# Output stage of a Mamba block with a quantised gated MLP: the down product in three bf16 parts, block by block, and the transposes of y in two pairs

**Profiler page.** The page is one execution under the profiler, slowest core; times in us unless marked ns, Lnnn a source line. Parts: engine busy times, 40 slices in busy tenths (PEclk is TensorE's granted clock), DMA queues, the critical chain, the costliest instruction groups (busy, mean ns, idle before and its releaser), DMA issues. The chain is left out here.

```text
span 6067.2 us, 147986 instructions
## 1 busy us (share of the span) xinstructions
PE 5249.1 (87%) x37915; PEld 2525.2 (42%) x38396; DVE 5520.7 (91%) x3491; ACT 3368.2 (56%) x7982; POOL 2596.0 (43%) x6848
## 2 busy tenths in 40 slices
PE   2898848888888998888988888988888988879998
PEld 1333323444444444444444444444444444436665
DVE  8799968999999999999999999999999999964433
ACT  1676645666666666666666666666666666631111
POOL 4244454444444444444444444444444444420000
PEclk9988869999999999999999999999999999989999
DMA  4788872222222222222222222222222222233232
GB/s 147 277 295 300 292 262 58 53 54 53 53 55 52 54 55 52 54 55 52 55 55 52 54 54 53 55 53 53 55 52 54 55 52 54 55 100 108 95 106 66
DMA packets 1105505, 547.14 MB, mean 90 GB/s; under 512 B 753744, under 2 KB 1015056, under 8 KB 1105056
## 3 DMA queue, kind: packets, MB, share of 16 engines
q1 hardware_dynamic: 1093776, 533.89, 32.6%
q10 hardware_dynamic: 11664, 12.52, 0.6%
HBM read 296.83 MB, written 249.82 MB: 90 GB/s over the span
## 5 line engine op out<-in xcount | busy, mean ns | idle before, releaser
L971 DVE TENSOR_TENSOR_SCAN s_h<-s_decay,s_ubank 128x1024 f32<-128x1024 f32 x2048 | 4460.8, 2297 | 34.5 <-ACT s_ubank L936 33.0
L923 ACT ACTIVATE s_decay<-s_abank 128x512 f32<-128x512 f32 x4096 | 2210.4, 595 | 2.1 <-PE s_abank L861 1.1
L846 PE MATMUL s_ybank<-s_h,s_window 128*8 128x256 f32 x16416 | 1947.9, 602 | 1.9 <-DVE s_h L971 1.9
L887 PE MATMUL s_ubank<-s_x,s_w 128*128 128x256 bf16 x8192 | 1245.8, 275 | 453.2 <-DVE s_h L971 375.6
L1008 POOL TENSOR_TENSOR s_carry<-s_decay,s_h 128x64 f32<-128x64 f32 x2032 | 881.1, 434 | 1750.4 <-ACT s_decay L923 1575.2
L936 ACT ACTIVATE s_ubank<-s_seed 128x64 f32<-128x64 f32 x2048 | 478.2, 233 | 1709.0 <-PE s_ubank L887 1344.5
L861 PE MATMUL s_abank<-s_x,s_a 128*128 128x256 bf16 x8192 | 1254.5, 274 | 53.6 <-DMA s_w<-scratch_b_rows 50.7
L887 PEld LDWEIGHTS s_ubank<-s_x,s_w 128*128 128x128 bf16 x8192 | 675.7, 98 | 1198.0 <-DVE s_h L971 1098.3
L861 PEld LDWEIGHTS s_abank<-s_x,s_a 128*128 128x128 bf16 x8192 | 758.4, 98 | 215.8 <-issue 51.0
L1012 POOL TENSOR_TENSOR s_seed<-s_carry,s_first 128x64 f32<-128x64 f32 x2048 | 657.9, 321 | 164.5 <-ACT s_first L929 4.1
L846 PEld LDWEIGHTS s_ybank<-s_h,s_window 128*8 128x8 f32 x16416 | 377.0, 97 | 839.3 <-issue 730.3
(11 more groups left out here) (123 smaller groups left out, 3196.9 us busy)
## 6 DMA issues: line engine op xcount, KB each, us to landing
s_x<-scratch_u_rows SPq DMA_DIRECT2D x4096, 32.0 KB
scratch_u_rows<-p_u_turn SPq DMA_DIRECT2D x90, 1024.0 KB, 6.4
scratch_delta_rows<-p_dparts SPq DMA_DIRECT2D x136, 512.0 KB, 5.7
s_x<-scratch_delta_rows SPq DMA_DIRECT2D x1024, 64.0 KB, 2.7
scratch_y<-s_y SPq DMA_DIRECT2D x1036, 16.0 KB
scratch_sz<-p_sz SPq DMA_DIRECT2D x16, 1024.0 KB, 5.8
scratch_u<-p_u SPq DMA_DIRECT2D x16, 1024.0 KB, 7.3
s_w<-scratch_b_rows SPq DMA_DIRECT2D x256, 64.0 KB, 2.4
```

What stands on the lines that cost most here:

```text
L846: last = nc.tensor.matmul(y_bank[32 * ct:32 * ct + WIN, 1 - x, :], window[:, of, (at + t) * WIN:(at + t + 1) * WIN], H[:, 1 - x, :, t], st ...
L887: last = nc.tensor.matmul(dst.rearrange("p q (a t) -> p a q t", t=2), w2[:, g, 4 * s + 2 * x + e, :], x2[:, s, :, 2 * x + e, q:q + 32, :], ...
L923: nc.scalar.activation(dst.rearrange("p x q t -> p q x t"), a_bank[:, b].rearrange("p j r (x t) -> p (j r) x t", x=2), ACT.Exp).then_inc(e ...
L971: nc.vector.tensor_tensor_scan(H[:, x, PT * p:PT * p + PT, :].rearrange("p q t -> p (q t)"), decay[:, x * (1 + c % 2), p].rearrange("p q t ...
```

**Timings so far.**

| What | Value |
|---|---|
| time, median of 3 | 6069.9 us |
| the profiled execution's own time, and its span | 6068.98 us, 6067.2 us |
| busy over the span: PE, DVE, ACT, POOL | 87%, 91%, 56%, 43% |
| DVE scan, L971 | 4460.8 us busy |
| gate and up products, L1186 (x1120 recorded) | 250.8 us busy |
| down product, L1196, 128x256 f32 (x768) | 170.0 us busy, 10.6 us idle before it |
| silu, L1230, 128x512 (x96) | 57.3 us busy, mean 597 ns |
| hid, L1289, 128x512, on DVE (5500 to 6067 us) | mean 688 ns |

**Reference program.**

```python
# x: 4 x 2048 x 256; d_inner 512, state 64; HIDDEN = 768
y = jnp.transpose(ys, (1, 0, 2)) + u * D      # ys: result of the scan
y = y * jax.nn.silu(z)
out = residual + y @ W_out
x = x + out                                   # x1 in the kernel
h0 = _layernorm(x)
gate = jnp.einsum('bsd,hd->bsh', h0, w_gate * (1 / 127))
up = jnp.einsum('bsd,hd->bsh', h0, w_up * (1 / 127))
h = jax.nn.silu(gate) * up
x = x + jnp.einsum('bsh,dh->bsd', h, w_down * (1 / 127))
```

**Change tried.** The f32 copy of the down weights goes; they stay bf16. Each block of `hid` is split in three bf16 parts: ScalarE rounds it (part 0), VectorE takes the rest in place, ScalarE rounds the rest (part 1), VectorE writes what is left (part 2). The down product runs block by block over the hidden rows (m outermost), each block waiting for its own parts; its token groups 0 and 2 go to `ob`, 1 and 3 to a bank pair of `gu`. The final addition is split in two accordingly. The order of a tile on each engine is written out in `step`: the transposes of y come in two pairs with gate/up block 0 between them, and the gating of y in the same two pairs; on VectorE block 3 of `hid` comes between the moments and the normalised x.

```diff
-        wd_bf = sb("o_wd_bf", [P, MH, DM], BF16)
-        wd = sb("o_wd", [P, MH, DM])
+        wd = sb("o_wd", [P, MH, DM], BF16)
...
+        hparts = sb("o_hparts", [P, 3, MH, TW], BF16)
...
-                else:
-                    pe.wait_ge(hid_done, i * 6 + 12)
-
-                    pe.wait_ge(x1_done, NT + 1 if last_tile else i + 3)
-                    for g in range(SUB):
-                        for m in range(MH):
-                            last = nc.tensor.matmul(ob[:, g, :], hid[:, m, g * P:(g + 1) * P], wd[:, m, :],
-                                                    start=(m == 0), stop=(m == MH - 1))
-                    last.then_inc(down_ready, 1)
-
-            over_tiles(pe, first, second)
...
+            def turn_y(i, blocks):
+                if 0 in blocks:
                     pe.wait_ge(y_loaded, i * 16 + 16)
+                for m in blocks:
+                    if m < 2:
+                        pe.wait_ge(xrest_done, i * 2 + m + 1)
+                    else:
+                        pe.wait_ge(y_taken, i * 4 + m + 3)
+                    for g in range(SUB):
+                        last = nc.tensor.transpose(tr[:, m % 2, g * P:(g + 1) * P], y[:, g, m * P:(m + 1) * P], ident[:, :])
+                    last.then_inc(tr_ready, 1)
+
+            def project(i):
+                pe.wait_ge(gated, i * 4 + 8)
+                pe.wait_ge(out_done, i * 2 + 2)
+                pe.wait_ge(x1_done, i + 1)
+                for g in range(SUB):
                     for m in range(MI):
+                        last = nc.tensor.matmul(ob[:, g, :], yg[:, m, g * P:(g + 1) * P], w_out[:, m, :],
+                                                start=(m == 0), stop=(m == MI - 1))
+                last.then_inc(proj_ready, 1)
+
+            def turn_x(i):
+                pe.wait_ge(xf_done, i * 4 + 4)
+                pe.wait_ge(y_taken, i * 4 + 8)
+                for kk in range(KD):
                     for g in range(SUB):
+                        last = nc.tensor.transpose(tr[:, kk, g * P:(g + 1) * P],
+                                                   xf[:, g, kk * P:(kk + 1) * P], ident[:, :])
+                    last.then_inc(tr_ready, 1)
+
+            def gate_up(i, m):
+                if m == 0:
+                    pe.wait_ge(xpart3, i * 2 + 2)
+                pe.wait_ge(hid_done, i * 6 + m + 5)
+                if m == 1:
+                    pe.wait_ge(out_done, i * 2 + 4)
+                for r in range(2):
+                    for n in range(3 * KD):
+                        kk, part = n // 3, n % 3
+                        last = nc.tensor.matmul(gu[:, m % 2, r, :], wgu[:, r, kk, m * P:(m + 1) * P],
+                                                xparts[:, part, kk, :], start=(n == 0), stop=(n == 3 * KD - 1))
+                last.then_inc(gu_ready, 1)
+
+            def down(i, more):
+                pe.wait_ge(x1_done, i + 3 if more else NT + 1)
+                for m in range(MH):
+                    pe.wait_ge(h3_done, i * MH + m + 1)
+                    for g in (0, 2, 1, 3):
+                        if m == 0 and g == 1:
+                            pe.wait_ge(hid_done, i * MH + 12)
+                        to = gu[:, 1, g // 2, 0:DM] if g % 2 else ob[:, g, :]
+                        for part in range(3):
+                            last = nc.tensor.matmul(to, hparts[:, part, m, g * P:(g + 1) * P], wd[:, m, :],
+                                                    start=(m == 0 and part == 0), stop=(m == MH - 1 and part == 2))
+                last.then_inc(down_ready, 1)
+
+            def opening():
+                turn_y(0, (0, 1, 2, 3))
+                project(0)
+                turn_x(0)
+
+            def step(i, s, more):
+                if more:
+                    turn_y(i + 1, (0, 1))
+                gate_up(i, 0)
+                if more:
+                    turn_y(i + 1, (2, 3))
+                gate_up(i, 1)
+                gate_up(i, 2)
+                if more:
+                    project(i + 1)
+                for m in range(3, MH):
+                    gate_up(i, m)
+                if more:
+                    turn_x(i + 1)
+                down(i, more)
+
+            over_tiles(pe, opening, step)
...
+            def parts_of_x(i):
                 act.wait_ge(gu_ready, i * MH + MH)
                 for kk in range(KD):
                     act.wait_ge(tr_ready, i * 6 + 9 + kk)
                     nc.scalar.activation(xparts[:, 0, kk, :], tr[:, kk, :], ACT.Identity).then_inc(xpart1, 1)
+
+            def second_parts_of_x(i):
                 for kk in range(KD):
                     act.wait_ge(xrest_done, i * 2 + 3 + kk)
                     nc.scalar.activation(xparts[:, 1, kk, :], xrest[:, kk, :], ACT.Identity).then_inc(xpart2, 1)
 
+            def slot(i, m):
+                if m < MH:
                     act.wait_ge(gu_ready, i * MH + MH + m + 1)
                     act.wait_ge(hid_done, i * MH + m + 5)
                     nc.scalar.activation(sg[:, m % 2, :], gu[:, m % 2, 0, :], ACT.Silu,
                                          scale=WSCALE).then_inc(silu_done, 1)
+                if 1 <= m <= MH:
+                    if m == 1:
+                        act.wait_ge(down_ready, i + 1)
+                    act.wait_ge(hid_done, i * MH + MH + m)
+                    nc.scalar.activation(hparts[:, 0, m - 1, :], hid[:, m - 1, :], ACT.Identity).then_inc(h1_done, 1)
+                if m >= 2:
+                    act.wait_ge(hrest_done, i * MH + m - 1)
+                    nc.scalar.activation(hparts[:, 1, m - 2, :], hid[:, m - 2, :], ACT.Identity).then_inc(h2_done, 1)
+
+            def opening():
+                parts_of_x(0)
+                second_parts_of_x(0)
+
+            def step(i, s, more):
+                for m in range(MH):
+                    slot(i, m)
+                if more:
+                    parts_of_x(i + 1)
+                slot(i, MH)
+                if more:
+                    second_parts_of_x(i + 1)
+                slot(i, MH + 1)
+
+            over_tiles(act, opening, step)
...
-            nc.vector.tensor_copy(wd[:, :, :], wd_bf[:, :, :]).then_inc(w_wide, 1)
...
+            def skip(i, blocks):
+                if 0 in blocks:
                     dve.wait_ge(u_loaded, i * 16 + 16)
                     dve.wait_ge(sz_loaded, i * 16 + 16)
                     dve.wait_ge(proj_ready, i + 1)
+                for m in blocks:
+                    dve.wait_ge(tr_ready, i * 6 + 5 + m)
+                    nc.vector.scalar_tensor_tensor(out=yg[:, m, :], in0=u[:, m, :], scalar=dskip[:, m:m + 1],
+                                                   in1=tr[:, m % 2, :], op0=ALU.mult,
+                                                   op1=ALU.add).then_inc(y_taken, 1)
+
+            def gate(i, blocks):
+                for m in blocks:
+                    dve.wait_ge(y_taken, i * 4 + 5 + m)
+                    nc.vector.tensor_tensor(yg[:, m, :], yg[:, m, :], sz[:, m, :], ALU.mult).then_inc(gated, 1)
+
+            def moments(i, s):
+                dve.wait_ge(res_loaded, i * 16 + 16)
+                dve.wait_ge(proj_ready, i + 2)
+                nc.vector.tensor_tensor(x1[:, s], ob[:, :, :], res[:, :, :], ALU.add).then_inc(x1_done, 1)
+                dve.wait_ge(x1_done, i + 2)
+                for g in range(SUB):
+                    nc.vector.bn_stats(stats[:, g, :], x1[:, s, g, :]).then_inc(stats_done, 1)
+                dve.wait_ge(stats_done, i * 4 + 4)
+                nc.vector.memset(spare[:, 0:1], 0.0)
+                for g in range(SUB):
+                    nc.vector.bn_aggr(mv[:, g, :], stats[:, g, :]).then_inc(mv_done, 1)
+                dve.wait_ge(mv_done, i * 4 + 4)
+                nc.vector.tensor_scalar(veps[:, :], mv[:, :, 1], EPS, None, ALU.add).then_inc(veps_done, 1)
+
+            def normed(i, s):
+                dve.wait_ge(rstd_done, i + 1)
+                dve.wait_ge(tr_ready, i * 6 + 4)
+                for g in range(SUB):
+                    nc.vector.tensor_scalar(xf[:, g, :], x1[:, s, g, :], mv[:, g, 0:1], rstd[:, g:g + 1],
+                                            ALU.subtract, ALU.mult).then_inc(xf_done, 1)
+
+            def rest_of_x(i):
+                for kk in range(KD):
+                    dve.wait_ge(xpart1, i * 2 + 1 + kk)
+                    nc.vector.tensor_tensor(xrest[:, kk, :], tr[:, kk, :], xparts[:, 0, kk, :],
+                                            ALU.subtract).then_inc(xrest_done, 1)
+
+            def slot(i, m):
+                if m < MH:
+                    dve.wait_ge(silu_done, i * MH + m + 1)
+                    nc.vector.scalar_tensor_tensor(out=hid[:, m, :], in0=gu[:, m % 2, 1, :], scalar=WSCALE,
+                                                   in1=sg[:, m % 2, :], op0=ALU.mult, op1=ALU.mult).then_inc(hid_done, 1)
+                if 1 <= m <= MH:
+                    dve.wait_ge(h1_done, i * MH + m)
```

(108 more changed lines are left out.)

**Predicted.** TensorE was taken to set the output stage's pace: 2.6 + 2.4 - 0.3 = 4.7 us for each of 15 tiles, 71 us, plus 2.6 us (last tile) and 1.5 us (copy), together 75 us; predicted 5994 us, range 5978 to 6016.

**Outcome.** The kernel now needs 1.6% less time.

The changed kernel takes 5969.75 us (median of 5 runs, 5968.86 to 5970.02) against 6069.9 us. The ratio is 0.9835, 95% interval 0.9822 to 0.9849: 100 us faster, where 76 us was forecast (5994 us). The time lies 8 us under the lower end of the range, 5978 us.

What follows compares the result with a forecast made beforehand.

Steps and rivals of the forecast that it cites:

- Down product: Output stage: 24 f32 products of 0.44 us become 72 bf16 products of 0.11 us, 2.6 us less per tile.
- The slower outcome: Down product: weight loads of 98 ns not hidden, 4.2 us more per tile, kernel at 6099 us; slower given 0.03.
- Waits: TensorE, per tile: 1.20 us between transposes of y and 1.2 of 1.40 us before last gate/up block go, 2.4 us.
- The wait before the down product: TensorE ahead of the down product: its 0.62 us wait for hid stays whole, as hid 5 is still needed early.
- Stalls in the tail: End of a tile: parts of blocks 4 and 5 share engines with the split of x; 0.3 us per tile allowed.
- Work on VectorE and ScalarE: Twelve part operations each, about 8 us on VectorE and 0.6 us apiece on ScalarE; VectorE at some 24 of 34 us, not the bound.
- Widening copy: Copy of the down weights to f32 (1536 wide): dropping it saves about 1.5 us.

**Why the direction was right and the size short.**

The main cause of the 100 us is that TensorE, which sets the pace of the output stage, no longer waits for VectorE and runs the down product faster: a tile of 512 tokens went from 39.63 to 32.99 us, of which 4.1 us were waits and 2.54 us the product. Further kernels part the change in the same way. The two reorderings (y transposes in two pairs, hid of block 3 before the normalised x), with f32 hid (the gated hidden values) and the down product group by group, took 6022.6 us, 47 us under the kernel before. (That kernel kept the down product's split over two pairs of banks too; what this is worth by itself wasn't measured, but its tile is 3.4 us shorter, of which the waits that the reorderings remove are 3.3 us.) The down product by block in f32 took 6009.3 us, 13 us less. The bf16 parts took it to 5969.75 us, 39.5 us less.

The forecast had the faster product right and priced the waits too low: two were mis-sized, and a third was taken to stay.

- **Down product: right.** The forecast was 72 bf16 products at 0.11 us each instead of 24 f32 ones at 0.44 us, 2.6 us less per tile. The stretch went from 10.46 to 7.92 us, 2.54 us less, and with f32 put back alone the kernel took 6009.3 us, 39.5 us more, 2.44 us a tile. Six of the products start every 0.655 us, 0.109 us each, at a granted clock of 1.00, which is 2.4 GHz. The Trainium skill, "TensorE: Matmul & The Clock Gate", section "Back-to-back issue gap", gives N / 2.4 + 2.5 ns at the full clock as the isolated gap between products of N columns, by which 256 columns are 109.2 ns. The trace has the same spacing in a stream of weight loads and products: the load of 98 ns ahead of each product is hidden.
- **The slower outcome, that it named as the strongest against it: ruled out.** Weight loads in the open would have made a product 0.2 us (72 of them are 14.4 us; the 14.8 us in the forecast are 0.206 us each). They take no time of their own in the changed kernel's trace, where six products with six loads start every 0.655 us.
- **Waits: the term that was mis-sized.** The forecast had 1.2 us for the wait between the transposes of y and 1.2 us for the wait ahead of the last gate/up block, 2.4 us. They gave 1.63 to 1.89 us and 1.56 us. Of the second, 0.2 us of its 1.40 us had been left standing, and they went too. The larger error is in how idle time was read. The time that a row shows as idle begins at the modelled end of the group before, yet groups that follow each other without a wait overlap by 0.16 us: 12 products are written with 2.75 us while the next group starts 2.59 us after them. So a wait costs its idle time and 0.16 us. With the old order of hid put back alone the row said 1.40 us and PE lost 1.57 us a tile. Two small waits weren't counted either: about 0.3 us within the second pair of transposes (in the trace with the pairs put back together, 1.15 us instead of 0.87 us), and 0.18 us, with its own 0.16 us, ahead of gate/up block 2 in every other tile. With the transposes put back together alone the kernel took 5994.65 us, 24.9 us more; a tile took 1.83 us more. The Trainium skill, "TensorE: Matmul & The Clock Gate", section "Single matmul latency", has (398 + N) / 2.4 ns for one product and thus 272 ns for 256 columns; the rows' 273 ns less the 109 ns between starts are the same 0.16 us. Those 273 ns rest on modelled ends; what shows the cost of a wait without them is the 1.57 us, which is taken from start to start.
- **The wait before the down product: wrong.** The forecast left it whole (0.62 us), because the down product still needs hid of block 5 early. In the new order only the third group of the first block needs it, as that group goes to the gate/up bank that hid of block 5 reads. VectorE's row:

```profile
5501.10 0.69 DVE L1328 SCALAR_TENSOR_TENSOR o_hid<-o_gu,o_sg 128x512 f32<-128x512 f32 x1 [0.19 <-ACT o_sg L1245]
```

  Hid 5 starts at 5501.10 us and takes 0.69 us; the products in the other banks start at 5501.14, and the first product in that bank at 5501.85, 0.06 us after hid is done and 0.71 us after the start. The wait ran under work that was free to go. That gave 0.78 us a tile. With only the order of the groups turned round, so that the gate/up banks came first, the kernel took 5982.8 us, 13 us more. In the last tile, where no transposes of x lie between the last gate/up block and the down product, that wait shows: 0.76 us.
- **Stalls in the tail: wrong, though near.** 0.3 us per tile was allowed for the parts of the last blocks. There were none: the last part is done 5.8 us after the down product starts, and PE comes to block 5 at 6.6 us. That only holds because the product goes block by block. With the groups outermost, so that all parts must be there first, PE waited 5.79 us a tile, the clock fell, and the kernel took 6096.0 us, slower than the kernel before. In that order the parts cost 73 us (with f32 hid it took 6022.6 us); block by block they gained 39.5 us.
- **Work on VectorE and ScalarE: right.** VectorE came to about 24 us in a tile of 33 (29.0 of 40 us in the window from 5480) and didn't become the bound; with no part operations at all, TensorE's product in f32 explained the time.
- **Widening copy: wrong.** 1.5 us was given for dropping the copy of the down weights to f32. It took 0.96 us, and without it TensorE stood idle 0.8 us less ahead of the first transposes (13.76 us for 14.57 us); but the second pair of them waits for the loads of u and sz, and that wait grew from 7.08 to 8.07 us. It gave nothing.

In sum per tile: 2.54 for 2.6 (product), 3.3 for 2.4 (two waits), 0.78 for 0 (third wait), 0 for -0.3 (tail): 6.64 for 4.7 us, which over 15 tiles is 29 us more than forecast. 3.6 us of it were lost in the first looped tile (the first whose transposes of y run beside the work of a tile before it), as follows, and 1.5 us with the copy; 1.25 us came from an earlier start of that tile, which is luck and no effect of the change that can be shown, and 0.3 us from the last one: 25 us in all, 100 instead of the 75 us that the forecast's terms add up to.

The first looped tile gave 3.0 us and not 6.6 us. Two rows after, then one before:

```profile
5439.09 1.97 PE L1148 MATMUL o_tr<-o_ident,o_y 128*128 128x128 f32 x8 [0.62 <-DVE o_xrest L1322]
5442.18 4.54 PE L1179 MATMUL o_gu<-o_xparts,o_wgu 128*128 128x512 bf16 x12 [1.12 <-POOL o_xparts L1391]
```

```profile
5440.34 3.66 PE L1157 MATMUL o_tr<-o_ident,o_y 128*128 128x128 f32 x16 [0.62 <-DVE o_xrest L1280]
```

In both kernels the granted clock is still about half there (0.55 before, at the transposes of y; 0.58 after, in gate/up block 0). Before, 3.66 us of short transposes ran at that rate; after, a gate/up block did, 4.54 us for 2.75 us. And with only two of the four transposes ahead of it, that block waits 1.12 us for GpSimd's part of x, a wait that the kernel before doesn't have. From the first of these transposes to the output projection the stretch grew from 11.63 to 13.51 us, where the steady tiles lost 1.76 us of it.

**What to carry to other kernels.**

Take what a wait costs from start to start of the groups around it, not from the idle time beside it; here each wait was 0.16 us dearer than written, three or four of them a tile. When a product is fed by a chain on other engines, order it so that the operands and banks that come last are touched last: the same 72 products took 5969.75 us by block, 5982.8 us by block with the banks that come free last touched first, and 6096.0 us with all operands needed at the start.

**What the runs showed of the hardware.**

- **The clock was at half behind a wait of 5.79 us.** With all parts needed first, PE stood idle for 5.79 us; the granted clock read 1.00 (2.4 GHz) as the wait began, 0.50 (1.2 GHz) for the first products behind it, and 1.00 again 6.0 us after PE had resumed: 2.1 us a tile on top of the wait. In the kernel before, with idle times up to 1.40 us in each tile, it read 1.00 in each of the steady windows read.
- **GpSimd and VectorE hold each other up.** Where both subtract with two inputs in SBUF, both take longer. The timeline of all engines of the changed kernel, in the tail of one tile:

```profile
5504.70 0.68 DVE L1336 TENSOR_TENSOR o_hparts<-o_hid,o_hparts 128x512 bf16<-128x512 f32 x1
5504.71 3.25 POOL L1391 TENSOR_TENSOR o_xparts<-o_xrest,o_xparts 128x512 bf16<-128x512 f32 x2 [7.64 <-ACT o_xparts L1239]
...
5505.70 1.25 DVE L1336 TENSOR_TENSOR o_hparts<-o_hid,o_hparts 128x512 bf16<-128x512 f32 x1 [0.31 <-ACT o_hparts L1254]
```

  VectorE's subtraction at 5505.70 took 1.25 us for its usual 0.68 us; the one at 5504.70, which began just ahead of GpSimd's first, kept its 0.68 us. GpSimd's, instruction by instruction (duration ns, min/median/max), in the changed kernel, in the f32 kernel by block, and in the kernel before:

```profile
L1391 POOL TENSOR_TENSOR o_xparts<-o_xrest,o_xparts x32: 1154/1607/1701, 5439.8 to 5935.2; 128x512 bf16<-128x512 f32 x32
```

```profile
L1375 POOL TENSOR_TENSOR o_xparts<-o_xrest,o_xparts x32: 1152/1159/1161, 5440.6 to 5968.5; 128x512 bf16<-128x512 f32 x32
```

```profile
L1312 POOL TENSOR_TENSOR o_xparts<-o_xrest,o_xparts x32: 1153/1157/1162, 5441.0 to 6026.8; 128x512 bf16<-128x512 f32 x32
```

  The Trainium skill, "SBUF — State Buffer", section "Who interferes with whom", says that a VectorE instruction with two SBUF inputs contends with a GpSimd instruction that reads SBUF. The trace agrees; the second of GpSimd's ended 2 us before PE needed the result (5507.96 against 5509.94), so it cost nothing here.
- **Traces reach the output stage's first looped tile up to 3 us apart.** The first looped transposes of y began at 5439.09 us in the changed kernel's trace and at 5442.09 us in that of the kernel with the groups turned round, though nothing ahead of them differs. The changed kernel's own five executions lie within 1.2 us, so whether this goes with the execution or with the program stays open. Differences of a few microseconds in a time of 6000 are better read within the stage: there, the kernel with the groups turned round is 11.1 us longer, not 14.1.
